# Last norms in consecutive events with scale and shift in the output product, and the first quarter's mean and tokens ahead of the second quarter's rows

### What is the reference?

```python
y = y_tok.reshape(B, L, D)                     # expert layer 0, rows gathered back, then h = h + nan_to_num(y)
# _L1_attn_ref(x = layernorm(h)):
content, values, key_ph, gate = ...            # token products of x
ctx = jnp.cumsum(x @ kce_w + kce_b, axis=1)
pos = jnp.arange(1, L + 1).reshape(1, L, 1)
storage_in = jnp.concatenate([x, ctx / pos], axis=-1)
...                                            # phases, cumulative memories, retrieval
combined = mh_out + kv_ret
mu = combined.mean(-1, keepdims=True)
var = combined.var(-1, keepdims=True)
lnx = (combined - mu) / jnp.sqrt(var + 1e-05) * ln_g + ln_b
return x + (lnx @ out_w + out_b)
# then h = h + _L1_ffn_ref(layernorm(h)):
rh = jax.nn.relu(features @ router_w1 + router_b1)
expert_logits = jax.nn.softmax(rh @ router_w2 + router_b2, axis=-1)
top_w, top_i = jax.lax.top_k(expert_logits, 2)
routing_weights = jax.nn.softmax(top_w, axis=-1)
...                                            # three products per expert, weighed sum of the two chosen
```

### Which lines change?

- The list begins with the reciprocal of the positions (`places`). The first quarter's transpose, mean and tokens come ahead of, or between, the parts of the second quarter's rows and norm. GpSimd writes the positions before it waits for the expert rows, issues four instead of three tiles of the second quarter's gathers ahead of the first scale, and all of the third quarter's and none of the fourth's ahead of the second scale.
- The scale `ln_g` and shift `ln_b` of norm 2 are no longer applied by GpSimd to each quarter. `ln_g` is multiplied into the rows of the output weights once, and `ln_b` goes through the unscaled weights once into a row that is added in place of `out_b`.
- The eight events of a quarter's norms 2 and 3 and the product stand at `norm_at`, seven of them in consecutive `x`, and the last transpose two behind. The router's parts stand at `gate_at`, one per `x`, and its last softmax and weights are an event of their own (`weighed`). From `x` = 23 on there is one expert step per `x`; the list of `x` is two longer, and what is left of the steps follows.

```diff
 RS = 1.0 / np.sqrt(float(PP))


-GB, CVB, KSB, GTB, AOB, LNG, LNB, OB, RB2, WD = (
-    0, 8, 264, 392, 394, 658, 722, 786, 850, 856)
+GB, CVB, KSB, GTB, AOB, OB, RB2, WD, OBX = (
+    0, 8, 264, 392, 394, 658, 722, 728, 733)
 NBIAS = 861


...
@@ -325,46 +325,18 @@

-        ROOM, EARLY, PER = 16, True, 2
         steps1 = [(p, th, ep) for p in range(NP) for th in range(2) for ep in range(3)]
-        head1 = [(kind, p) for p in range(NP) for kind in ("router", "logit", "gates")]
-        body1 = [("step", k) for k in range(len(steps1) + 3)]
-        given = []
-
-        def ffn_events(x):
-
-            heads = 0
-            while head1 and heads < (1 if x is not None else 2):
-                kind, p = head1[0]
-                if x is not None and x <= NJ * (p + 1) + 13:
-                    break
-                events.append(head1.pop(0))
-                given.append((kind, p, x))
-                heads += 1
-            done = 0
-            while body1 and (x is None or done < PER):
-                k = body1[0][1]
-                p = steps1[min(k, len(steps1) - 1)][0]
-                now = [g for g in given if g[0:2] == ("gates", p)]
-                if x is not None and (not now or now[0][2] == x):
-                    break
-                if x is None and not now:
-                    while ("gates", p) in head1:
-                        kind, n = head1[0]
-                        events.append(head1.pop(0))
-                        given.append((kind, n, None))
-                events.append(body1.pop(0))
-                done += 1
-                if x is None and head1 and k % 2 == 1:
-                    kind, n = head1[0]
-                    events.append(head1.pop(0))
-                    given.append((kind, n, None))
-
-        events = [("gathered", 0), ("centre", 1, 0), ("variance", 1, 0), ("gathered", 1), ("centre", 1, 1),
-                  ("transpose", 1, 0), ("mean", 0), ("variance", 1, 1), ("hidden", 0), ("tokens", 0, 0),
-                  ("tokens", 0, 1), ("transpose", 1, 1), ("widths", 0), ("sines", 0), ("mean", 1), ("weights", 0),
+        ROOM, FIRST, PER = 16, 23, 1
+        norm_at = {0: (8, 9, 10, 11, 12, 13, 14, 16), 1: (14, 15, 16, 17, 18, 19, 20, 22),
+                   2: (20, 21, 22, 23, 24, 25, 26, 28), 3: (26, 27, 28, 29, 30, 31, 32, 34)}
+        gate_at = {0: 19, 1: 23, 2: 29, 3: 35}
+        todo = [("step", k) for k in range(len(steps1) + 3)]
+
+        events = [("places", 0), ("gathered", 0), ("centre", 1, 0), ("variance", 1, 0), ("transpose", 1, 0), ("mean", 0),
+                  ("gathered", 1), ("hidden", 0), ("centre", 1, 1), ("variance", 1, 1), ("tokens", 0, 0), ("tokens", 0, 1),
+                  ("transpose", 1, 1), ("widths", 0), ("sines", 0), ("mean", 1), ("weights", 0),
                   ("cosines", 0), ("chunk", 0)]
-        for x in range(NT + 14):
+        for x in range(NT + 16):
             p, k = divmod(x, NJ)
             if x < NT:
                 events.append(("features", x))
@@ -382,15 +354,20 @@
                 events.append([("gathered", p + 2), ("centre", 1, p + 2), ("variance", 1, p + 2),
                                ("normalize", 1, p + 2), ("transpose", 1, p + 2), ("mean", p + 2)][k])
             for p in range(NP):
-                k = x - NJ * (p + 1) - 2
-                if 0 <= k <= 11 and k not in (3, 9, 10):
-                    events.append((("centre", "variance", "normalize", "", "transpose", "product",
-                                    "centre", "variance", "normalize", "", "", "transpose")[k], 2 + k // 6, p))
+                for n, name in enumerate((("centre", 2), ("variance", 2), ("normalize", 2), ("transpose", 2),
+                                          ("product", 0), ("centre", 3), ("variance", 3), ("transpose", 3))):
+                    if norm_at[p][n] == x:
+                        events.append((*name, p))
+            for p in range(NP):
+                if 0 <= x - gate_at[p] <= 3:
+                    events.append((("router", "logit", "weighed", "gates")[x - gate_at[p]], p))
             if x == ROOM:
                 events.append(("room", 0))
-            if EARLY:
-                ffn_events(x)
-        ffn_events(None)
+            for _ in range(PER if x >= FIRST else 0):
+                k = todo[0][1]
+                if x > gate_at[steps1[min(k, len(steps1) - 1)][0]] + 3:
+                    events.append(todo.pop(0))
+        events += todo

         ffn_order = [("h1", 0), ("h1", 1), ("y", 0), ("h1", 2), ("y", 1), ("yb", 0), ("h1", 3), ("y", 2), ("yb", 1),
                      ("y", 3), ("yb", 2), ("yb", 3)]
@@ -536,6 +513,8 @@
                    (W["e1b"][r, :], t["L1_ffn_expert_b1"].rearrange("(ep e) h -> e h ep", e=2)[a]),
                    (W["e2b"][r, :], t["L1_ffn_expert_b2"].rearrange("(ep e) h -> e h ep", e=2)[a]),
                    (W["sgb1"][32 * a:32 * a + 32, :], t["L1_attn_sg_b1"].unsqueeze(1)),
+                   (W["lng"][r, :], t["L1_attn_ln_g"].unsqueeze(1)),
+                   (W["lnb"][r, :], t["L1_attn_ln_b"].unsqueeze(1)),
                    (W["rb1"][32 * a:32 * a + 32, :], t["L1_ffn_router_b1"].unsqueeze(1))]
             prep += [(W["hop1b"][0:32, 64 * a:64 * a + 64], t["L1_attn_hop_w1"][64:96]),
                      (W["kskb"][0:64, 64 * a:64 * a + 64], t["L1_attn_ksk_w1"][64:128]),
...
@@ -926,6 +904,7 @@

             def product(p):

+                pe.wait_ge(S["out_scaled"], 1)
                 for h in range(2):
                     emptied(pe, ("xt", 2, p, h))
                 for h in range(2):
@@ -1025,10 +1004,13 @@
                     last = pe.transpose(ps[0:R, m * 128:(m + 1) * 128], YS[:, n % 2, m * R:(m + 1) * R], ident)
                 last.then_inc(done, 1)

+            pe.wait_ge(S["shift_rows"], 1)
+            ps, done = take(pe, "out_bias")
+            pe.matmul(ps[0:R, 0:128], QF[:, 0, 0:R], W["outw"], start=True, stop=True).then_inc(done, 1)
             for event in events:
                 kind, x = event[0:2]
                 if kind == "transpose":
-                    transposes(x, xn_tile, event[2], S["lnx"] if x == 2 else S[f"normed{x}"])
+                    transposes(x, xn_tile, event[2], S[f"normed{x}"])
                 elif kind == "hidden":
                     hidden(x)
                 elif kind == "tokens":
@@ -1292,8 +1274,6 @@

             pool.memset(big[:, 0:1], 1.0e4).then_inc(S["big"], 1)
             pool.memset(big[:, 1:2], -1.0e4).then_inc(S["big"], 1)
-            pool.wait_ge(S["y_stored"], 16 * 4)
-
             def gather(p, js=range(NJ)):
                 for j in js:
                     for a in range(2):
@@ -1308,20 +1288,23 @@

                 pool.wait_ge(S["normed1"], p + 1)
                 link(pool.tensor_tensor(pairs(H, p), pairs(H, p), pairs(XN, p), ALU.add))
-                pool.tensor_tensor(pairs(H, p), pairs(H, p), rows(bias[0:R, OB:OB + D], 2 * NJ), ALU.add)\
+                if p == 0:
+                    pool.wait_ge(S["out_bias"], 1)
+                pool.tensor_tensor(pairs(H, p).rearrange("r (j a) d -> r j (a d)", a=2),
+                                   pairs(H, p).rearrange("r (j a) d -> r j (a d)", a=2),
+                                   rows(bias[0:R, OBX:OBX + 128], NJ), ALU.add)\
                     .then_inc(S["h_pre"], 1)
-
-            gather(0)

             pool.iota(out=pos1, pattern=[[1, L]], base=1, channel_multiplier=0,
                       allow_small_or_imprecise_dtypes=True).then_inc(S["pos"], 1)
-            gather(1, range(3))
+            pool.wait_ge(S["y_stored"], 16 * 4)
+            gather(0)
+            gather(1, range(4))
             scale(1, 0)
-            gather(1, range(3, NJ))
+            gather(1, range(4, NJ))
             gather(2)
-            gather(3, range(3))
             scale(1, 1)
-            gather(3, range(3, NJ))
+            gather(3)

             for event in events:
                 kind, x = event[0:2]
@@ -1335,13 +1318,6 @@
                     pool.tensor_scalar(GA[:, 5, g], GA[:, 5, g], RS, None, ALU.mult).then_inc(S["rg"], 1)
                 elif kind == "variance" and not (x == 1 and event[2] < 2):
                     scale(x, event[2])
-                elif kind == "normalize" and x == 2:
-
-                    p = event[2]
-                    pool.wait_ge(S["normed2"], p + 1)
-                    link(pool.tensor_tensor(pairs(XN, p), pairs(XN, p), rows(bias[0:R, LNG:LNG + D], 12), ALU.mult))
-                    pool.tensor_tensor(pairs(XN, p), pairs(XN, p), rows(bias[0:R, LNB:LNB + D], 12), ALU.add)\
-                        .then_inc(S["lnx"], 1)
                 elif kind == "room":

                     k = jobs[("ao", NT - 1)]
@@ -1591,10 +1567,13 @@
                 act.wait_ge(S["route1"], 3 * p + 2)
                 act.activation(g1[:, 3, :], g1[:, 2, :], ACT.Exp).then_inc(S["route1_ex"], 1)

-            def gate_tiles(p):
+            def last_softmax(p):

```

(35 more changed lines are left out.)

### What does the profiler show before the change?

The page is one execution under the profiler, slowest core; times in us unless marked ns, Lnnn a source line. Parts: engine busy times, 40 slices in busy tenths (PEclk is TensorE's granted clock), DMA queues, the critical chain, the costliest instruction groups (busy, mean ns, idle before and its releaser), DMA issues.

```text
span 1426.3 us, 26246 instructions
## 1 busy us (share of the span) xinstructions
PE 1163.8 (82%) x9789; PEld 741.6 (52%) x9789; DVE 810.9 (57%) x1763; ACT 643.1 (45%) x1370; POOL 552.9 (39%) x1126
## 2 busy tenths in 40 slices
PE   4599999999999999999999963603287865785688
PEld 3355666656666666666666642201265654653443
DVE  3445555655566566565666522225798989835432
ACT  0326555555554555555455421301546546443444
POOL 3201445734545545455454443178512224212100
PEclk9769999999999999999999986955676777677889
DMA  3100000000000000000000011112000000000000
GB/s 81 20 1 2 2 2 2 5 5 2 4 2 2 2 2 2 2 2 2 2 3 2 2 30 60 62 16 21 7 1 1 1 1 1 12 1 6 11 11 17
DMA packets 31290, 14.59 MB, mean 10 GB/s; under 512 B 27570, under 2 KB 28562, under 8 KB 31165
## 3 DMA queue, kind: packets, MB, share of 16 engines
q1 hardware_dynamic: 26557, 11.01, 3.2%
q0 software_dynamic: 4608, 1.91, 1.5%
HBM read 6.52 MB, written 7.27 MB: 10 GB/s over the span
## 4 chain that ended last, share of the span: by engine, by line
PE 74%; DVE 15%; issue 4%; POOL 2%; ACT 2%; DMA 2%; SPq 0%; DVEq 0%; POOLq 0%; ACTq 0%
PE psum L753 20%; PE psum L734 10%; PE psum L662 8%; PE psum L725 7%; PE psum L709 3%; PE psum L1001 3%; PE psum L647 2%; PE psum L981 2%; PE psum L572 1%; DVE arena L1971 1%; PE psum L991 1%; PE psum L1016 1%; PE psum L667 1%; PE psum L850 1%; PE psum L804 1%
## 5 line engine op out<-in xcount | busy, mean ns | idle before, releaser
L1436 ACT ACTIVATE arena<-psum 125x500 f32<-125x500 f32 x576 | 306.8, 585 | 338.8 <-PE psum L734 338.8
L1777 DVE TENSOR_REDUCE arena<-psum 125x1 f32<-125x500 f32 x384 | 242.6, 673 | 203.1 <-PE psum L662 202.9
L662 PE MATMUL psum<-arena 32*125 32x500 f32 (+1 forms) x1536 | 324.5, 520 | 0.6 <-ACT arena L1427 0.6
L753 PE MATMUL psum<-arena,XN 125*64 125x250 f32 x2304 | 307.9, 388 | 0.2 <-ACT arena L1436 0.2
L734 PE MATMUL psum<-arena 32*125 32x250 f32 x2304 | 291.7, 370 | 0.0
L734 PEld LDWEIGHTS psum<-arena 32*125 32x125 f32 x2304 | 214.6, 183 | 11.8 <-issue 1.0
L753 PEld LDWEIGHTS psum<-arena,XN 125*64 125x64 f32 x2304 | 140.3, 136 | 121.2 <-issue 78.6
L1780 DVE TENSOR_REDUCE arena<-psum 125x2 f32<-125x500 f32 x192 | 121.4, 674 | 71.9 <-PE psum L662 71.9
L1193 POOL TENSOR_TENSOR lnst<-lnst,mhalf 125x12 f32<-125x12 f32 x14 | 32.2, 2297 | 256.9 <-DVE lnst L1756 256.9
L662 PEld LDWEIGHTS psum<-arena 32*125 32x125 f32 x1536 | 128.1, 184 | 4.1 <-issue 2.4
L725 PE MATMUL psum<-arena,onesb 3*125 3x500 bf16 x576 | 122.4, 422 | 1.4 <-DMA arena<-arena 1.4
(11 more groups left out here) (337 smaller groups left out, 1951.3 us busy)
## 6 DMA issues: line engine op xcount, KB each, us to landing
arena<-arena SPq DMA_DIRECT2D x192, 1.5 KB
expert_in<-XN SPq DMA_DIRECT2D x8, 256.0 KB, 4.8
arena<-expert_in SPq DMA_DIRECT2D x4, 512.0 KB, 5.1
expert_out<-arena SPq DMA_DIRECT2D x4, 512.0 KB, 2.6
out<-H SPq DMA_DIRECT2D x16, 93.8 KB
expert_in<-XN,slot_in POOLq DMA_INDIRECT x48, 2.5
XN<-expert_out,slot_out POOLq DMA_INDIRECT x48, 3.9
arena<-in_L_ffn_w SPq DMA_DIRECT2D x2, 256.0 KB
```

The source lines that it names most:

```text
L662: last = pe.matmul(ps[0:R, at_:at_ + hi - lo], QH[row:row + 32, b, g, j * R:(j + 1) * R], KH[row:row + 32, b, g, lo:hi], start=True, stop= ...
L753: last = pe.matmul(ctx_bank[64 * h2:64 * h2 + 64, 0:THIRD], XN[:, p, c, a, :], PR[:, x % 4, h2, i * THIRD:(i + 1) * THIRD], start=(c == 0) ...
L1436: act.activation(PR[:, x % 4, h2, :], st_bank[(2 * x + h2) % 3][0:R, 0:2 * THIRD], ACT.Exp)\
L1777: dve.reduce_max(MX[:, q % 2, 0, 2 * h2 + tile:2 * h2 + tile + 1], ps[0:R, 0:2 * THIRD], AX)\
```

### How long did it take before?

| | |
|---|---|
| time, median of 3 runs | 1428.61 us (1426.0 to 1433.91) |
| the profiled execution: its own time | 1428.26 us |
| its span | 1426.3 us |
| TensorE busy | 1163.8 us (82%) |
| VectorE busy | 810.9 us (57%) |
| ScalarE busy | 643.1 us (45%) |
| GpSimd busy | 552.9 us (39%) |

### What was predicted before the run?

The prediction took one quarter's latency to bind at the front, VectorE's nearly constant work to about 1250 us, then TensorE's idle gaps between quarters. Sum: 16 + 2 + 23 = 41 us, from 1428.6 to 1388 us; range 1373 to 1405 us.

### Did it help?

Faster: a run takes 4.1% less time than it did.

The changed kernel takes 1370.82 us (median of 4 runs, 1370.04 to 1371.48) against 1427.81 us before (median of 4): ratio of the means 0.9593, 95% interval 0.9564 to 0.9623 (of the medians, 0.9601). It is 57 us faster; the prediction was 1388 us with a range down to 1373.

What follows compares the result with a forecast made beforehand.

Steps and rivals of the forecast that it cites:

- the front: Start of the span behind the expert layer: reciprocal and mean ahead of the second quarter's rows, tokens about 18 us earlier; 16 us.
- The last part: End of the span: norm and router chains run beside the expert steps, one per event; 70% of TensorE's idle time, 23 us.
- the three gaps between the quarters: TensorE between the last quarters' expert steps: 6.48 us of work in 22, 3.15 in 14, 4.92 in 12; 33.5 us idle.
- VectorE's load doesn't stop the steps: End of the span: VectorE fits its 31.9 us of work from the three gaps between its gating products; within the 23 us.
- The slower end: In-order queues: TensorE and ScalarE stop 3 us for VectorE in each of 17 interleaved events, front's gain lost; about 1446 us, chance 0.02.
- The stretch between first chunk and first gates: To about 1250 us VectorE is nearly always busy with the same operations; order shifts by an event, 2 us for first routing.
- gives back a little: Front: GpSimd, with all the last quarter's gathers behind the second scale, loses a little of about 18 us, leaving 16 us.
- More gathers ahead of the first scale delay nothing: Front: GpSimd scales the first quarter's norm at 953.87 after idling 3.20 us, so two more gathers ahead cost nothing.

### Why was the prediction right in its direction and too small in its size?

The measured gain is 57 us, the forecast was 41, and the time lies 2 us below the range. The main cause of the outcome is the list of events behind the front: with only that list put back, the kernel took 1410.4 us, 39.6 us more than the changed kernel's 1370.8. With the list kept and only the norms at their old distances it took 1382.8 us. So 27.6 of the 39.6 us belong to the expert steps and router events, spread one per event between the parts of the last norms, and 11.9 us to the closer norms. The front put back alone cost 12.4 us, scale and shift on GpSimd alone 2.5 us, hardly more than the 2 us by which the kernel before itself differed between these comparisons. The three add up to 54.5 of the 57 us.

- **The last part, forecast 23 us, measured 38.6 us. This is the step that failed.** The forecast took TensorE's idle time in the three gaps between the quarters, 33.5 us, counted 70% of it, and held TensorE's busy time fixed. Two terms were mis-sized. The idle time from the first gates to the end was 40.0 us, with the stops outside the three gaps, and 11.0 us of it are left: 29.0 us, or 72% of it, so the share was sized well and what it was taken of was too small. And the busy time isn't fixed, a term that the forecast put at nothing: TensorE worked for 122.7 instead of 132.3 us, at a granted clock of 0.96 instead of 0.85 of 2.4 GHz. That is 9.6 us on top; 0.8 us of it is work moved ahead of the first gates, and 6.6 us lie in the router logits, the gate transposes and the first products of the expert steps, which stood in the old stops of 7 to 15.5 us or right behind them. With the old list put back 38.2 us of idle time and a clock of 0.86 were there again, with 128.4 us of work. The Trainium skill, "TensorE: Matmul & The Clock Gate", section "What's actually happening", says that the throttled clock is the default and that activity releases it; the rows agree in the old gaps, at 0.65 to 0.75, and in the stages between, at 0.90 to 0.96. Two rows show busy stretches in which it was not released: six token tiles, with TensorE busy for 18.48 of 18.5 us, and with the norms at their old distances 15.5 us without a hole, both at 0.50.
- **VectorE's load doesn't stop the steps: right.** VectorE had to fit its norm and router work between the gating products. It does, and the longest stop of TensorE behind the first gates is 2.81 us. The slower end, stops of 3 us in each of 17 events, didn't come.
- **The stretch between first chunk and first gates, forecast 2 us, measured 10 us: this term was too small as well.** The list of events accounts for 5.0 us: with the old list the stretch takes 223.6 instead of 218.6 us, and the stop at the first routing is 4.4 instead of 0.7 us. The two GpSimd passes account for at most 3.6 us more (222.2 us with them put back, in the slowest run of that kernel, of which the median is only 2.5 us above). The forecast saw the passes as work beside the path. But this stretch is VectorE's, and VectorE was 5.1 us busier in it with the passes beside it. The Trainium skill, "GPSIMD Engine Reference", section "Specifications", says that GpSimd shares its SBUF interfaces with VectorE, with contention for instructions with two SBUF inputs; the trace agrees, as a pair of VectorE's two-input products took 5.47 us while GpSimd added the residuals, and 2.37 us without.
- **The front, forecast 16 us, measured 9.5 us at the first chunk and 12.4 us by the run that put it back.** The order of events was read rightly: the tokens started 16.4 us earlier, the forecast said 18. The term that failed is their length. The forecast moved them as they stood, at 1.65 us per tile behind a TensorE that had worked up to that moment. Now it stands still for 9.1 us ahead of them, waiting for VectorE to treat the second quarter's rows, and a tile takes 3.06 us: 8.6 us are given back. With extra products in that hole the tiles took 1.65 us again, but the kernel took 1370.9 us, no less, because GpSimd came no earlier to the reciprocal roots of the gates, which stand in its queue behind its gathers and the residual sums. With those sums moved behind the roots as well it took 1366.9 us. So GpSimd was a second limit right behind the first, of which the forecast had said only that it "gives back a little". What the moved sums alone would give was not tried.
- **More gathers ahead of the first scale delay nothing: right.** GpSimd idled 1.02 us ahead of it where it had idled 3.20 us, and began it at 954.76 us instead of 953.87. Its first gather was as much later, 921.84 instead of 920.95.

With the norms at their old distances TensorE's idle time behind the gates is nearly as small (11.8 us) as in the changed kernel (11.0). The 11.9 us are a gates event one place later in the list, 6.1 us, and a stretch behind it that is 6.0 us longer, mostly by a clock of 0.92 instead of 0.96. Why the clock rises later there stays open. Steps and router events were not tried apart.

### What carries over to other kernels?

Closing TensorE's gaps paid twice here: the idle time, and the work behind each gap that had run at the lower clock; so price both, from the granted clock of the gap and of the stages beside it. The other way round, work pulled ahead to a place with a hole before it can cost more there than in the trace it is read from, as the tokens did at 3.06 instead of 1.65 us a tile. And when one wait is shortened, look at what each other engine reaches at that time: GpSimd's queue, which had idled for 7.5 us ahead of the gate roots in the kernel before, was the next to hold.

### What was not expected of the hardware?

- The token products of one tile took 1.65 us behind uninterrupted work and 3.06 us behind a stop of 9.1 us, for all six tiles: the granted clock was 0.50, the level of 1.2 GHz, to the last of them, though TensorE was busy for 18.48 of these 18.5 us. It had been 1.00 in the 3.0 us ahead of the stop.
- With GpSimd adding the residuals beside it, VectorE's pair of 125x1024 products took 5.47 us instead of 2.37, and the sum behind it 2.17 instead of 0.69; after the residual sums had been moved away from it, the pair took 2.37 us in the same place, and instructions further on, now beside the sums, took 1.5 to 1.9 us instead of 0.3 to 0.4.
